# Statistics of the next batch moved into the last units of the output stage, Fourier pieces into its first 48 units, projection wholly beside the layer

### What does this kernel compute?

```python
# layer 0
xp = einsum('bchw,mc->bmhw', x, w_in)              # 256 -> 16 channels
fs = fftshift(fft2(xp))
enh = (abs(fs) + EPS) * gain * exp(1j * angle(fs)) # gain from the weights
x = x + einsum('bmhw,cm->bchw', ifft2(ifftshift(enh)).real, w_out)
# layer 1
mu, var = mean(x, axis=(1, 2, 3)), var(x, axis=(1, 2, 3))
y = (x - mu) * rsqrt(var + EPS) * gn_w + gn_b
y = einsum('oc,bchw->bohw', w_in, mean_2x2(y))     # 128 x 128 pixels
y, gate = y[:, :128], y[:, 128:]
y = silu(depthwise_conv3x3(y, w_dw))
y = 0.5 * (bidir_scan_rows(y) + bidir_scan_cols(y))
y = einsum('oc,bchw->bohw', w_out, y * sigmoid(gate))
out = x + resize(y, (256, 256), 'bilinear')
```

### Which lines change?

- The statistics leave stage D. Those of batch 0 stand at the end of its own B; those of batches 1 to 3 stand in the E of the batch before, their 8 steps in units 51 to 58 and the chain behind them in units 59 to 62. They use four loads in flight (before: two), and one pair of PSUM banks, 6 and 7, that the Fourier pieces use as well (before: two pairs in turn).
- In unit i TensorE runs the products of step i-51 ahead of the unit's own matmuls; VectorE, after preparing rows and ahead of the unit's additions, runs the cross sum of the step before and then the pooling of step i-51.
- The 76 Fourier pieces go into the first 48 units of E in place of all 64.
- The 12 halves of A that stood beside the statistics go into the layer: halves 0 to 31 beside its first 32 steps, and 32 (before: 20) beside the 36 steps that follow.
- The stores of the three parts are issued after the last unit of E, and the layer's wait for them stays in D.

```diff
-def halves_in_stats(it):
-
-    return [it]
-
-
-TAIL = (8, 9, 10, 11)
-
-
 def halves_in_layer(s):
 
     if s < 32:
-        return [12 + s]
-    return range(44 + 20 * (s - 32) // 36, 44 + 20 * (s - 31) // 36) if s < 68 else []
+        return [s]
+    return range(32 + 32 * (s - 32) // 36, 32 + 32 * (s - 31) // 36) if s < 68 else []
 
 
 def pieces_of(i):
 
-    return range(PIECES * i // 64, PIECES * (i + 1) // 64)
+    return range(PIECES * i // 48, PIECES * (i + 1) // 48) if i < 48 else ()
+
+
+FIRST_STAT = 51
+
+
+def stat_of(i):
+
+    return [i - FIRST_STAT] if 0 <= i - FIRST_STAT < 8 else []
 
 
...
-        xe_t = [yv(q * 1024, 1024) for q in range(2)]
-        xq_t = [yv(2048 + q * 1024, 1024) for q in range(2)]
-        vsum = [yv(4096 + q * 512, 512) for q in range(2)]
-        pe_t, res = yv(5120, 2048), yv(7168, 2048)
-        part = [yv(9216 + j * 1024, 1024).bitcast(BF16) for j in range(3)]
+        xe_t = [yv(q * 1024, 1024) for q in range(4)]
+        xq_t = [yv(4096 + q * 1024, 1024) for q in range(4)]
+        vsum = [yv(8192 + q * 512, 512) for q in range(2)]
+        pe_t, res = yv(9216, 2048), yv(0, 2048)
+        part = [yv(11264 + j * 1024, 1024).bitcast(BF16) for j in range(3)]
...
+            def start_stats(b):
+                for q in range(2):
+                    sp.wait_ge(s[f"xe_out{q}"], 128 * (b + 1))
+                if b:
+                    sp.wait_ge(s["up_rows"], 32 * (b - 1) + 24)
+
+            def load_stats(b, it):
+                if it >= 4:
+                    sp.wait_ge(s["st_done"], 8 * b + it - 3)
+                sp.dma_start(xe_t[it % 4], xe_d[b].rearrange("m (g n) -> (m g) n", g=8)[:, it * 1024:(it + 1) * 1024])\
+                  .then_inc(s[f"st_in{it % 4}"], 16)
+                second = proj_d[b, :, :, CM:2 * CM, :].rearrange("(g q) k m n -> q k m g n", q=4)[it // 2]
+                for j in range(2):
+                    sp.dma_start(xq_t[it % 4][:, j * 512:(j + 1) * 512], second[2 * (it % 2) + j]).then_inc(s[f"st_in{it % 4}"], 16)
+
+            def store_parts(b):
+                for sem, i, src in (("part_a", 0, 0), ("part_a", 3, 0), ("part_a", 5, 0), ("part_b", 1, 1), ("part_b", 4, 1), ("part_c", 2, 2)):
+                    sp.wait_ge(s[sem], b + 1)
+                    sp.dma_start(ps_d[b, i].rearrange("m (g n) -> (m g) n", g=8), part[src]).then_inc(s["ps_out"], 16)
...
                             for n in pieces_of(i - 2):
                                 around_piece(other, n)
+                            if i == FIRST_STAT - 2:
+                                start_stats(other)
+                                for it in range(4):
+                                    load_stats(other, it)
+                            for it in stat_of(i - 2):
+                                if it + 4 < 8:
+                                    load_stats(other, it + 4)
                         load_upto(use_of["E", b, i] + SLOTS - 2)
                     if other is not None:
-                        for i in (62, 63):
-                            for n in pieces_of(i):
-                                around_piece(other, n)
+                        store_parts(other)
...
+            def gram_step(b, it):
+                q = it % 4
+                pe.wait_ge(s[f"st_in{q}"], 48 * (2 * b + it // 4 + 1))
+                if it:
+                    pe.wait_ge(s["st_done"], 8 * b + it)
+                else:
+                    pe.wait_ge(s["h2_st"], 16 * b + 16)
+                    pe.wait_ge(s["xe_st"], 16 * b + 16)
+                for h in range(2):
+                    px = slice(h * 512, h * 512 + 512)
+                    mm(bank[:, 6 + h, :], gram[:, :], xe_t[q][:, px], start=True, stop=False)
+                    last = mm(bank[:, 6 + h, :], twice[:, :], xq_t[q][:, px], start=False, stop=True)
+                last.then_inc(s["gram_ps"], 1)
+
+            def total(b):
+                pe.wait_ge(s["tot_in"], b + 1)
+                mm(bank[:, 6, 0:2], ones[:, :], stat[:, 0:2], start=True, stop=True).then_inc(s["tot_ps"], 1)
...
+                    for it in range(8):
+                        gram_step(b, it)
+                    total(b)
...
-                    for it in range(8):
-                        q = it % 2
-                        pe.wait_ge(s[f"st_in{q}"], 48 * (4 * b + it // 2 + 1))
-                        if it >= 2:
-                            pe.wait_ge(s["st_done"], 8 * b + it - 1)
-                        for h in range(2):
-                            px = slice(h * 512, h * 512 + 512)
-                            mm(bank[:, 2 * q + h, :], gram[:, :], xe_t[q][:, px], start=True, stop=False)
-                            last = mm(bank[:, 2 * q + h, :], twice[:, :], xq_t[q][:, px], start=False, stop=True)
-                        last.then_inc(s["gram_ps"], 1)
-                        if other is not None:
-                            for a in halves_in_stats(it):
-                                project_after(a)
...
+                            for it in stat_of(i):
+                                gram_step(other, it)
+                            if i == FIRST_STAT + 10:
+                                total(other)
...
+            def split_a(b):
+                act.wait_ge(s["ve_stat"], 16 * (b + 1))
+                A(part[0], pe_t, ACT.Copy).then_inc(s["part_a"], 1)
+
+            def split_b(b):
+                act.wait_ge(s["res_a"], b + 1)
+                A(part[1], res, ACT.Copy).then_inc(s["part_b"], 1)
+                act.wait_ge(s["var_set"], b + 1)
+                A(stat[:, 5:6], stat[:, 4:5], ACT.Abs_reciprocal_sqrt).then_inc(s["var_root"], 1)
...
+                            if i == FIRST_STAT + 9:
+                                split_a(other)
+                            if i == FIRST_STAT + 11:
+                                split_b(other)
...
+            vs = Steps(dve, "ve_stat")
+
+            def stat_pool(b, it):
+                q = it % 2
+                dve.wait_ge(s[f"st_in{it % 4}"], 48 * (2 * b + it // 4 + 1))
+                if it == 0 and b:
+                    dve.wait_ge(s["up_rows"], 32 * (b - 1) + 24)
+                xr = xe_t[it % 4].rearrange("p (r a w) -> p r a w", a=2, w=SIDE)
+                if it >= 2:
+                    vs.wait()
+                vs.done(tt(vsum[q].rearrange("p (r w) -> p r w", w=SIDE), xr[:, :, 0, :], xr[:, :, 1, :], ALU.add))
+                vs.wait()
+                vp = vsum[q].rearrange("p (n a) -> p n a", a=2)
+                vs.done(stt(pe_t[:, it * 256:(it + 1) * 256], vp[:, :, 0], 1.0, vp[:, :, 1], ALU.mult, ALU.add,
+                            accum_out=sum_xe[:, it:it + 1]))
+
+            def stat_cross(b, it):
+                q = it % 4
+                dve.wait_ge(s["gram_ps"], 8 * b + it + 1)
+                stt(xq_t[q], bank[:, 6:8, :].rearrange("p k n -> p (k n)"), 1.0, xe_t[q], ALU.mult, ALU.mult,
+                    accum_out=cross[:, it:it + 1]).then_inc(s["st_done"], 1)
+
+            def stat_sums(b):
+                dve.wait_ge(s["st_done"], 8 * b + 8)
+                dve.wait_ge(s["pool_done"], 64 * (b + 1))
+                dve.wait_ge(s["square_done"], 64 * (b + 1))
+                v.reduce_sum(stat[:, 0:1], sum_x[b % 2], AX.X)
+                v.reduce_sum(stat[:, 1:2], sum_xx[b % 2], AX.X)
+                v.reduce_sum(stat[:, 2:3], cross, AX.X)
+                v.reduce_sum(stat[:, 3:4], sum_xe, AX.X)
+                dve.drain()
+                tt(stat[:, 1:2], stat[:, 1:2], stat[:, 2:3], ALU.add)
+                stt(stat[:, 0:1], stat[:, 3:4], wsum, stat[:, 0:1], ALU.mult, ALU.add)
+                dve.drain().then_inc(s["tot_in"], 1)
+
+            def stat_variance(b):
+                dve.wait_ge(s["part_a"], b + 1)
+                tt(res, pe_t, part[0], ALU.subtract).then_inc(s["res_a"], 1)
+                dve.wait_ge(s["tot_ps"], b + 1)
+                ts(stat[:, 2:4], bank[:, 6, 0:2], 1.0 / (SIDE * PIX), None, ALU.mult)
...
+            def stat_norm(b):
+                dve.wait_ge(s["part_b"], b + 1)
+                tt(part[2], res, part[1], ALU.subtract).then_inc(s["part_c"], 1)
+                dve.wait_ge(s["var_root"], b + 1)
...
+                    for it in range(8):
+                        stat_pool(b, it)
+                        stat_cross(b, it)
+                    stat_sums(b)
+                    stat_variance(b)
+                    stat_norm(b)
...
+                        if other is not None:
+                            for it in stat_of(i - 1):
+                                stat_cross(other, it)
+                            for it in stat_of(i):
+                                stat_pool(other, it)
                         xs = x_ready(dve, "E", b, i)
                         dve.wait_ge(s["up_ps"], u + 1)
                         for e in range(2):
@@ -1289,6 +1297,12 @@
                         if other is not None:
                             for m in pieces_of(i):
```

(119 more changed lines are left out.)

### What does the profiler show before the change?

How to read it: one execution, slowest core, us unless ns; L and a number is a source line. 1 busy time by engine, 2 the same in 40 slices (tenths; PEclk the granted TensorE clock), 3 DMA queues, 4 the chain that set the end, 5 groups by cost and what they waited for, 6 DMA issues and landing times.

```text
span 4484.7 us, 39806 instructions
## 1 busy us (share of the span) xinstructions
PE 3741.4 (83%) x12644; PEld 1625.4 (36%) x12644; DVE 3324.2 (74%) x4760; ACT 1748.4 (39%) x2430; POOL 400.1 (9%) x428
## 2 busy tenths in 40 slices
PE   4448689897888779987989959988789869997988
PEld 1116333333444323332444423333344433433332
DVE  3345479997777559988777758989777756898776
ACT  4543367782111147775111137778011104574000
POOL 0000000002211000001211100000311100002221
PEclk6669889998999989998999979999899989998999
DMA  9991688798898888788989898878898873456999
GB/s 334 312 321 50 209 303 284 255 316 306 333 334 319 321 315 280 264 289 289 358 327 326 326 332 294 283 258 310 316 333 329 321 268 117 127 171 224 407 410 403
DMA packets 355645, 1308.84 MB, mean 292 GB/s; under 512 B 43254, under 2 KB 45046, under 8 KB 289902
## 3 DMA queue, kind: packets, MB, share of 16 engines
q1 hardware_dynamic: 223342, 870.02, 56.2%
q10 hardware_dynamic: 132096, 436.28, 25.5%
HBM read 840.57 MB, written 465.58 MB: 291 GB/s over the span
## 4 chain that ended last, share of the span: by engine, by line
PE 56%; DMA 15%; DVE 12%; issue 7%; ACT 6%; ACTq 1%; POOL 1%; SPq 1%; DVEq 0%; POOLq 0%
PE bank L711 13%; PE bank L679 10%; PE bank L642 7%; PE bank L714 4%; DMA Z<-gate_d 4%; PE bank L660 4%; PE bank L663 3%; DMA ring<-in_x 3%; PE bank L562 3%; DVE ring L1288 3%; PE bank L594 2%; DMA Y<-proj_d 2%; PE bank L602 2%; PE bank L584 2%; PE bank L575 2%
## 5 line engine op out<-in xcount | busy, mean ns | idle before, releaser
L711 PE MATMUL bank<-Z,wup 128*128 128x512 f32 x2048 | 977.3, 618 | 105.6 <-DVE ring L1288 61.2
L1288 DVE TENSOR_TENSOR ring<-ring,bank 128x1024 f32<-128x1024 f32 x512 | 601.4, 1216 | 372.3 <-PE bank L714 367.9
L711 PEld LDWEIGHTS bank<-Z,wup 128*128 128x128 f32 x2048 | 392.7, 197 | 584.6 <-issue 422.9
L642 PE MATMUL bank<-Z,wpool 128*128 128x512 f32 x1024 | 500.3, 612 | 106.8 <-issue 58.1
L732 ACT ACTIVATE Z<-ring 128x2048 bf16<-128x2048 f32 x256 | 487.7, 1905 | 116.4 <-ACT Z L739 56.8
L679 PE MATMUL bank<-Y,taps 128*128 128x512 f32 x1040 | 473.4, 597 | 4.3 <-ACT Y L857 4.3
L1016 DVE TENSOR_TENSOR Z<-ring 128x1024 f32<-128x1024 f32 x256 | 312.1, 1219 | 191.1 <-DMA ring<-in_x 188.8
L938 POOL TENSOR_TENSOR Y<-Y,Z 128x512 f32<-128x512 f32 x128 | 174.3, 1362 | 3026.8 <-DMA Z<-gate_d 3026.5
L562 PE MATMUL bank<-ring,wproj 128*32 128x512 f32 x2048 | 303.4, 719 | 117.3 <-DMA ring<-in_x 74.0
L642 PEld LDWEIGHTS bank<-Z,wpool 128*128 128x128 f32 x1024 | 194.4, 194 | 408.7 <-issue 329.1
L660 PE MATMUL bank<-Y,wscan 128*128 128x512 f32 x512 | 307.8, 683 | 19.4 <-ACT Y L854 19.4
(11 more groups left out here) (163 smaller groups left out, 4334.4 us busy)
## 6 DMA issues: line engine op xcount, KB each, us to landing
ring<-in_x SPq DMA_DIRECT2D x512, 1024.0 KB, 8.1
out<-ring ACTq DMA_DIRECT2D x256, 1024.0 KB, 8.3
Z<-pool_d SPq DMA_DIRECT2D x256, 512.0 KB, 4.7
pool_d<-Z SPq DMA_DIRECT2D x128, 512.0 KB, 3.8
proj_d<-Z ACTq DMA_DIRECT2D x128, 256.0 KB, 5.9
sum_d<-Z SPq DMA_DIRECT2D x128, 256.0 KB, 4.3
gate_d<-Z ACTq DMA_DIRECT2D x128, 256.0 KB, 4.2
Z<-sum_d ACTq DMA_DIRECT2D x128, 256.0 KB, 6.1
```

The source lines that it names most:

```text
L642: mm(dst, wpool[:, h, o * P:(o + 1) * P], pl[j % 2][:, h, :], start=h == 0, stop=False)
L711: mm(bank[:, 2 * pair[e] + m, :], wup[:, h * P:(h + 1) * P], up[p % 2][:, a:a + 512], start=True, stop=False)
L1288: tt(xv, xv, bank[:, 2 * pair:2 * pair + 2, :].rearrange("p k n -> p (k n)"), ALU.add).then_inc(s["added"], 1)
```

### What were the times without the change?

| | |
|---|---|
| time, median of 3 (lowest to highest) | 4486.11 us (4462.87 to 4495.03) |
| the profiled execution: time, span | 4486.45 us, 4484.7 us |
| TensorE busy, weight loads beside it | 3741.4 us (83%), 1625.4 us |
| VectorE, ScalarE, GpSimd busy | 3324.2 us (74%), 1748.4 us (39%), 400.1 us (9%) |
| mean traffic | 292 GB/s |
| late in the layer of batch 1, 40 us from 1960: TensorE, VectorE, ScalarE busy, DMA share | 36.49, 37.25, 35.35 us, 0.90 |
| late in the layer of batch 3, 40 us from 4000: the same | 40.00, 39.73, 34.45 us, 0.65 |
| output of batch 0, 40 us from 1160: TensorE, VectorE, ScalarE busy, DMA share | 34.97, 31.20, 5.15 us, 0.91 |
| output of batch 3, 40 us from 4200: TensorE, VectorE busy, DMA share, traffic | 36.94, 31.61 us, 1.02, 407 GB/s |
| statistics of batch 0: from the last wait for xe_d (484.23) to the first matmul of the layer (582.00) | 97.8 us |
| statistics of batch 3, with no next batch beside them: 3630.01 to 3708.09 | 78.1 us |

### What was expected?

Dependence waits between TensorE, VectorE and ScalarE in the output stage (about 100 us per batch) were to outweigh the saving: 4486 - 250 + 84 + 300 = 4620 us, lowered to 4590 us for partial overlap, range 4450 to 4710.

### Faster or slower?

The edit cost 5.1% of the run time.

The kernel with the change takes 4714.01 us (median of four, 4700.43 to 4719.02) against 4486.92 us before: a ratio of 1.0507, 95% interval 1.0483 to 1.0531. It is slower by 5%, 227 us.

The account below looks back on a forecast made before the run.

Parts of the forecast that it names:

- The direction: Whole kernel: slower by over 1% at chance 0.66, within 1% at 0.14, faster by over 1% at 0.2.
- what the change saves: Statistics between output stage and layer: about 388 us in all, of which about 250 us would be saved.
- 12 more halves: Second half of three layers: VectorE busy 37.25 of 40 us, so 28 us more each, 84 in all.
- The waits of the denser Fourier pieces: Output stage: 28 of 48 units hold two pieces; some 16 TensorE waits against 8, 35 us per batch.
- its piece at half the clock: Output stage: after a 5.03 us wait for ScalarE's copy, TensorE runs a piece in 3.75 us, half the clock.
- the size of the ring: Eight output units with statistics: products, unit, additions, rows, cross sum in turn; 14.4 us per unit against 6.4, 60 us.
- The chain of small operations behind the eight steps: Output stage, behind the statistics' eight steps: some 8 us more.
- The last step: Whole kernel: from the summed 4620 us down to 4590 us, because the waits may overlap in part.
- The way to faster that the prediction named: Copies in time, ring hidden behind transfers: output stage grows only 45 us, layer 20; ends at about 4430 us.

### Why was the prediction right in its main cause and too small in its size?

**The main cause of the loss** is a ring between TensorE and VectorE in the eight output units that carry the statistics, units 51 to 58 of 64. The products of a step wait for the cross sum of the step before, as both use one pair of PSUM banks; the cross sum stands behind the additions of the unit before; and those wait for the unit's own matmuls, which stand behind the products. A unit took 16.3 us (130.6 us for eight) against 4.7 us for a unit with nothing beside it: 93 us per batch and 279 us in all, more than the whole loss of 227 us. With the products moved behind the unit's own matmuls, nothing else changed, the kernel fell from 4714.0 to 4563.8 us; with the ring cut on VectorE instead, by taking the cross sum in the unit of its own products, it took 4570.3 us (one run).

**The direction was right** (4590 us forecast, 4714 us measured), **and so was what the change saves.** The forecast had about 250 us less for the statistics' own stretches and 84 us more for 12 more halves beside each of three layers, 166 us net; measured are 152 us between the output stages and up to the first of them. The parts of it held too: 71.1 us of the statistics stay for batch 0 (forecast 75), 21.0 us for batch 1 (20), and the layer of batch 1 grew from 486.5 to 514.6 us, 28.1 us (28).

**The waits of the denser Fourier pieces were right in number and size, and half right in their cause.** The forecast was 16 waits in place of 8 in the first 48 units, and 35 us per batch. In batch 0 TensorE waited ahead of a piece 15 times there, 66.3 us in all, against 8 times and 34.2 us before, and the granted clock fell from 0.96 to 0.92. These units grew by 68.4 us; the other 16 would lose 37.8 us with the pieces (113.0 us before, against 16 x 4.7), so that 31 us are left. With the pieces moved and nothing else, the output stage of batch 0 grew by 36 us. But the prediction had TensorE wait for a copy by ScalarE that stands behind VectorE's additions. Of the 32 us of waits that were added, 15 are waits for VectorE's own part of the pieces (one wait of 5.4 us before, six of 20.7 us after), which stands behind the additions as well.

One change of order met both: with VectorE's part put ahead of the additions, units 1 to 47 fell from 421.4 to 385.3 us and the kernel to 4591.3 us (one run). In one wait for a copy, read closely, there was a second half that the prediction did not name: once VectorE had delivered, ScalarE first issued the unit's transfers, 3.4 us of them, and only then made the copy that TensorE needed.

That the 35 us came out is in part luck: eight more waits at the 5.03 us that the prediction quotes are 40 us, before its piece at half the clock is added, and only 64 of the 76 pieces have matmuls, so that 19 units hold two and not 28.

**The step that failed is the size of the ring.** The prediction gave 14.4 us per unit against 6.4 us and called that 60 us per batch; measured against the right base it was 93 us. Three terms make up the 33 us:

- The base. 6.4 us is a unit with one Fourier piece in it. The pieces had left these units, and their work was already counted as only moved, into the first 48 units. So the saving was used twice. The right base is 4.7 us, as a unit without pieces takes: 8 x 1.7 = 14 us per batch.
- The clock. The products were priced at 3.4 us, at full clock. In the ring TensorE stood idle up to 6.1 us in each turn, the granted clock of the stretch was 0.81, and the products took 6.66 us, mostly at half clock, in a turn of 16.87 us (3.64 us when the ring was cut). The ring measured 16.3 us on average and not 14.4: 8 x 1.9 = 15 us per batch. It is no more because the rows, priced at 2.8 us, took 1.2 to 2.4.
- Rounding: 8 x 8.0 us is 64, not 60.

The chain of small operations behind the eight steps was priced at 8 us and took about 3 (units 59 to 63 took 26.6 us, against 5 x 4.7). So the output stage grew by 129 us per batch in place of 103, three times: 387 us and not 300. The sum was 134 us over the time before, and the two profiled executions are 233 us apart. Of the 99 us between, 87 are the output stage's, and 14 the net saving's, which came out that much smaller; the end of the kernel gave 2 back.

**The last step failed too**: the sum was 4620 us, and the prediction went 30 us below it, "as the waits may overlap in part". They did not. A wait in units 1 to 47 and one in units 51 to 58 cannot overlap, as they are different stretches of the chain. With the products behind the unit's own matmuls and VectorE's part of the pieces ahead of the additions, both at once, the kernel took 4452.0 us, near the 4441 us that the two gains give when added. The upper end of the range, 4710 us, was missed by 4 us.

**The way to faster that the prediction named** needed the ring hidden behind transfers. It was the other way round: in the ring DMA was at 0.66, and only with the ring cut did the transfers fill the stretch (1.03) and hold the units at 9.5 us. Even with both causes mended (4452.0 us) the change is no better than the kernel before with its pieces in the same order (4442.6 us). Between these two kernels the move saves 152.7 us between the output stages (1658.3 to 1505.6 us in the three batches), and these stages pay 157.3 us for it (1347.9 to 1505.2 us): the statistics' work, put where TensorE and the transfers are busy, costs what its own stretch had cost.

The Trainium skill, Perfetto Trace Analysis, section Matmuls, advises that independent groups of matmuls rotate through different PSUM banks, so that reading one out overlaps the next. The 40.0 us that the products waited in batch 0, on one pair of banks, agree; but with the order of the engines' programs changed, units on that same pair took 8.1 us where their loads had landed, and TensorE followed itself there without a gap. A kernel with a second pair was not run: the output stage holds the other six banks.

### What carries over to other kernels?

When work moves into a stage of another kind, write its dependences down as a ring through the in-order programs and add up one turn: the last 16 units of a stage, where TensorE was 91% busy, became a place where two engines took turns. Then price the turn against the stage without the work that left it, and at the clock that the idle time in the turn will leave. The ring through a single buffer was cut here by putting the read-out of a step ahead of the engine's next long wait, and this cost no second buffer. Last, ask whether the stage has room for the moved work at all: here it had little, and the move with both faults mended was worth nothing.

### What did the runs show of the hardware that was not expected?

ScalarE's transfers cost it time that stands in no busy figure. In one wait of TensorE in the output stage of batch 0, three loads (1.89 us), two more (0.59 and 0.45) and a store (0.44) were issued one after the other, and the copy behind them started 3.49 us after ScalarE's last computing instruction, while TensorE waited 6.71 us; the profile calls both waits "issue".

The clock followed the ring: with the same matmuls, two instructions of the statistics' products took 1.71 us in the ring between TensorE and VectorE (half clock, granted mean 0.81 of the stretch) and 0.86 us with the ring cut (0.92 in its stretch).
